# Later row finishing, packed products of C and B, and routing moved across the border of a selective scan and a mixture of experts

**Profiler page.** How to read it: one execution, slowest core, us unless ns; L and a number is a source line. 1 busy time by engine, 2 the same in 40 slices (tenths; PEclk the granted TensorE clock), 3 DMA queues, 4 the chain that set the end, 5 groups by cost and what they waited for, 6 DMA issues and landing times. The chain is left out here.

```text
span 808.0 us, 17676 instructions
## 1 busy us (share of the span) xinstructions
PE 736.7 (91%) x5898; PEld 638.5 (79%) x5899; DVE 533.9 (66%) x885; ACT 472.8 (59%) x961; POOL 495.4 (61%) x619
## 2 busy tenths in 40 slices
PE   7899899898998997998998875978999999999993
PEld 5767788787787776786777775968999999999992
DVE  6879988888988899899867974353433343333430
ACT  3878798698897987887955754312322333223320
POOL 2698788787877976998976665453333443334420
PEclk9699999899999997999958988899999999999997
DMA  8568743243323422642544349162112111111000
GB/s 287 178 222 276 240 123 108 66 148 109 108 86 99 133 76 86 112 117 86 108 77 60 135 139 309 34 30 62 54 42 60 38 40 53 42 55 50 25 8 1
DMA packets 44375, 82.47 MB, mean 102 GB/s; under 512 B 6280, under 2 KB 14733, under 8 KB 44304
## 3 DMA queue, kind: packets, MB, share of 16 engines
q1 hardware_dynamic: 38288, 68.95, 29.1%
q0 software_dynamic: 6016, 12.61, 6.6%
HBM read 70.38 MB, written 13.91 MB: 104 GB/s over the span
## 5 line engine op out<-in xcount | busy, mean ns | idle before, releaser
L593 POOL TENSOR_TENSOR w_sb<-w_sb,Csb 128x512 f32<-128x512 f32 x202 | 255.5, 1273 | 85.3 <-DVE w_sb L1135 78.7
L936 PE MATMUL WW<-b_sb,xin 64*128 64x130 f32 (+2 forms) x2304 | 214.8, 305 | 34.7 <-DVE w_sb L1135 18.7
L936 PEld LDWEIGHTS WW<-b_sb,xin 64*128 64x128 f32 x2304 | 178.6, 202 | 83.4 <-issue 41.9
L1135 DVE TENSOR_TENSOR_SCAN w_sb<-WW,hlast,w_sb 128x512 f32<-128x512 f32 x152 | 189.0, 1270 | 23.2 <-PE WW L936 22.9
L830 ACT ACTIVATE dt<-WW,b1c 128x128 f32<-128x128 f32 x312 | 89.0, 369 | 188.8 <-PE WW L1034 180.1
L759 ACT ACTIVATE w_sb<-dt,negA 128x512 f32<-128x512 f32 x256 | 170.6, 709 | 13.2 <-DVE w_sb L1135 9.5
L1050 PE MATMUL misc<-w_sb,dt 128*128 x624 | 145.2, 387 | 9.7 <-issue 9.7
L972 PE MATMUL YY<-sm,w_sb 128*128 128x128 f32 x1024 | 151.6, 296 | 0.0
L1050 PEld LDWEIGHTS misc<-w_sb,dt 128*128 128x128 f32 x624 | 118.4, 195 | 25.7 <-issue 10.4
L653 POOL DMA_INDIRECT y_out<-CbX,ocol x39 | 44.7, 1146 | 148.6 <-DVE CbX L1443 148.0
L972 PEld LDWEIGHTS YY<-sm,w_sb 128*128 128x128 f32 x1024 | 120.5, 150 | 16.4 <-issue 2.9
(11 more groups left out here) (211 smaller groups left out, 741.9 us busy)
## 6 DMA issues: line engine op xcount, KB each, us to landing
w_sb<-c_rows SPq DMA_DIRECT2D x86, 256.0 KB
CbX<-c_rows SPq DMA_DIRECT2D x42, 256.0 KB
w_sb<-w_in SPq DMA_DIRECT2D x20, 512.0 KB, 6.1
token_rows<-row SPq DMA_DIRECT2D x8, 1024.0 KB
w_sb<-w_in SPq DMA_DIRECT2D x24, 256.0 KB
xin<-x_in SPq DMA_DIRECT2D x8, 512.0 KB
w_sb<-x_in SPq DMA_DIRECT2D x7, 512.0 KB, 10.1
b_sb<-b_in SPq DMA_DIRECT2D x1, 780.0 KB, 7.2
```

What stands on the lines that cost most here:

```text
L593: eng.tensor_tensor(hc[g % NHC], hb_of(g), Csb[i % NCS][:, :], ALU.mult).then_inc(s_hcp, 1)
L936: return eng.matmul(to[:, a:a + width], x_rows[rows, k, h * P:(h + 1) * P], band[rows, k, at:at + width], start=start, stop=not start, ski ...
L1135: eng.tensor_tensor_scan(hb_of(g) if pooled(g) else w_of(g), w_of(g), A[g % NA], hlast[(q - 1) % 2][:, h * N + n:h * N + n + 1] if q % NC ...
```

**Starting point.**

| what | value |
|---|---|
| device time, median of 3 | 813.06 us (807.86 to 819.75) |
| the profiled execution's own time | 809.83 us |
| its span in the profile | 808.0 us |
| granted TensorE clock, mean | 0.936 of full speed |
| busy: TensorE, its weight loads | 736.7 us (91%), 638.5 us (79%) |
| busy: VectorE, ScalarE, GpSimd | 533.9 us (66%), 472.8 us (59%), 495.4 us (61%) |

**Computes.**

```python
x = x + attn(layernorm(x))          # x: 2 x 2048 x 256
x = x + ffn(layernorm(x))

def attn(x):                        # N = 16 states, rank 64
    B_t, C_t = x @ W_B.T, x @ W_C.T
    dt = softplus(x @ W_dt1.T @ W_dt2.T + b_dt2)
    A = -exp(log_A)
    A_bar = exp(dt[..., None] * A)
    B_bar = (A_bar - 1) / (A + 1e-8) * x[..., None] * B_t[:, :, None, :]
    h[t] = A_bar[t] * h[t-1] + B_bar[t];  y[t] = sum_n h[t] * C_t[t]
    return y + D_skip * x

def ffn(x):                         # 8 experts, 1024 hidden
    e = argmax(softmax(x @ Wr + br))
    return gelu(x @ W1[e] + b1[e]) @ W2[e] + b2[e]
```

**Patch.**

- `VECTOR_UNITS` of chunks 1 to 6 go from 1, 6, 11 to 5, 8, 12. `finish_rows`, the statistics of the second norm and their aggregation go one place later among the scans; with unit 1 now on GpSimd, two VectorE products fewer come ahead of them. In slot `n == 1` TensorE adds the last y of the chunk before ahead of making w.
- C·B rows sit 32 columns apart, so one transpose replaces four; the four products with `table_of_u` read four row groups, two and two in different banks. The router's product is made with the weights (32 columns) held and the tokens moving, in four column groups, then copied by ScalarE and transposed (`routeT`, `route`).
- Hops move between slots; `bcd` is issued in two parts.
- At the border: `choose(1)` goes from the last chunk's scans to after them, rank(6) and `place_tokens(1)` behind it; the last chunk's `xnr0`, `xnr1`, `routeT` and `route` are all issued ahead of `outputs(0)`; 12 `enlist` scatters come in step 0 (before: 4 in each of steps 0 to 2) and the last 4 in step 1 (before: step 2).
- At the start: constants are made in another order, and VectorE builds `table_of_u`.

```diff
-VECTOR_UNITS = [(1, 6, 9, 12)] + [(1, 6, 11)] * 6 + [(1, 4, 7, 10, 13)]
+VECTOR_UNITS = [(1, 6, 9, 12)] + [(5, 8, 12)] * 6 + [(1, 4, 7, 10, 13)]
...
-        at = {1: ("cbt", q), 3: ("xn0", q + 1), 4: ("xn1", q + 1), 5: ("bcd", q + 1), 6: ("brow", q + 1),
-              7: ("dt2_0", q + 1), 10: ("dt2_1", q + 1), 13: ("u01", q), 14: ("u23", q), 15: ("vlast", q + 1)}
+        at = {1: [("cbt", q)], 3: [("xn0", q + 1), ("xn1", q + 1)], 4: [("bcd_a", q + 1)], 5: [("bcd", q + 1)],
+              6: [("brow", q + 1)], 7: [("dt2_0", q + 1)], 10: [("dt2_1", q + 1), ("vlast", q + 1)], 13: [("u_a", q)],
+              14: [("u01", q), ("u23", q)]}
...
-TAIL = LATE
+TAIL = (("rank", BATCHES[1][1] - 1),) + LATE
...
-                if isinstance(t, int) and t < 3:
-                    if t == 0:
-                        eng.wait_ge(s_lists, 16)
-                    enlist(1, range(16 + 4 * t, 20 + 4 * t))
+                    eng.wait_ge(s_lists, 16)
+                    enlist(1, range(16, 28))
                 put(t, u)
-                if isinstance(t, int) and t == 2:
+                if isinstance(t, int) and t == 1:
                     enlist(2, range(28, NT))
...
+            def u_product(k, q):
+                at = spot("u23" if k % 2 else "u01", q)[:, k // 2 * D:(k // 2 + 1) * D]
+                return eng.matmul(at, cbt[CS * k:CS * k + N + 1, :], table_of_u[CS * k:CS * k + N + 1, :],
+                                  start=True, stop=True)
...
-                    for i in range(TI):
-                        mm = eng.transpose(to[0:N + 1, i * P:(i + 1) * P], cbrow[:, i, :], ident)
+                    mm = eng.transpose(to[:, 0:P], cbrow[:, :, :].rearrange("p i n -> p (i n)"), ident)
...
+                elif name == "routeT":
                     wait_read(eng, "xnr1", q)
-                    for i in range(TI):
-                        for h in range(KD):
-                            mm = eng.matmul(to[:, i * E:(i + 1) * E], xnrT[h][:, i * P:(i + 1) * P],
-                                            col("wr", h * E, (h + 1) * E), start=(h == 0), stop=(h == KD - 1))
+                    for h in range(KD):
+                        for i in range(TI):
+                            mm = eng.matmul(to[CS * i:CS * (i + 1), 0:P], col("wr", h * CS, (h + 1) * CS),
+                                            xnrT[h][:, i * P:(i + 1) * P], start=(h == 0), stop=(h == KD - 1))
...
+                    if n == 1:
+                        add_y(KD * m - 4)
+                        add_y(KD * m - 3)
                     make_w(m + 2, 0)
                     make_w(m + 2, 1)
-                    add_y(KD * m - 4)
-                    add_y(KD * m - 3)
+                    if n != 1:
+                        add_y(KD * m - 4)
+                        add_y(KD * m - 3)
...
+                if isinstance(t, int) and t == 0:
+                    for hop in TAIL[0:5]:
+                        fill(*hop)
+                outputs(t, u)
                 if isinstance(t, int) and t == 1:
-                    fill("xnr1", NQ - 1)
-                outputs(t, u)
-                if isinstance(t, int) and t == 0:
-                    fill("xnr0", NQ - 1)
-                if isinstance(t, int) and t == 1:
-                    fill("route", NQ - 1)
-                if isinstance(t, int) and t == 2:
                     fill("rank", NQ - 1)
...
-                        if (j, gap) in ((4, 1), (5, 1)):
-                            finish_rows(q - 1, j - 4)
-                        if (j, gap) in ((6, 1), (7, 1)):
-                            ln2_stats(j - 6, q - 1)
-                        if (j, gap) == (8, 1):
+                        if (j, gap) in ((5, 1), (6, 1)):
+                            finish_rows(q - 1, j - 5)
+                        if (j, gap) in ((7, 1), (8, 1)):
+                            ln2_stats(j - 7, q - 1)
+                        if (j, gap) == (9, 1):
                             aggregate(1, q - 1)
...
-                    if last and (j, gap) in ((27, 0), (27, 1), (28, 0), (29, 0)):
-                        choose(1, 2 * j + gap - 54 - int(j == 29))
...
-            place_tokens(1)
+            for part in range(4):
+                choose(1, part)
             q = NQ - 1
             for i in range(2):
                 finish_rows(q, i)
             for i in range(2):
                 ln2_stats(i, q)
             aggregate(1, q)
+            place_tokens(1)
...
-                    if isinstance(t, int) and t == 2:
-                        for part in range(4):
-                            choose(2, part)
                     copy_xT(t + 2, (u + 2) % 4)
+                if isinstance(t, int) and t == 0:
+                    logits(NQ - 1)
+                    for part in range(4):
+                        choose(2, part)
...
                 finish(t, u, r)
                 if isinstance(t, int) and t == 1:
-                    logits(NQ - 1)
+                    place_tokens(2)
                 if isinstance(t, int) and t == 2:
-                    place_tokens(2)
                     last_table()
```

More of the change, by code:

```diff
@@ L42 @@
 CBD = 2 * N + R
+CS = 32
 MT = ROWS // P + E - 1
@@ L49 @@
 EPS = 1e-5
-SMALL = dict(ident=P, logA=KD * N, wr=KD * E, wcd=KD * CBD, wdt2=D, skip=D, band=HALF + 1, last=1,
+SMALL = dict(ident=P, logA=KD * N, wr=KD * CS, umask=1, wcd=KD * CBD, wdt2=D, skip=D, band=HALF + 1, last=1,
              b1=E * KH, tri=P, e_less8=E, e_base=E, tok0=NT, j128=32, tile_no=MT, br=E)
@@ L65 @@
 ODD = ("u01", "xn0", "bcd", "dt2_0", "dt2_1", "rank")
-UNEVACUATED = ("u01", "u23", "route", "rank", "lists")
-LATE = (("xnr0", NQ - 1), ("xnr1", NQ - 1), ("route", NQ - 1), ("rank", NQ - 1), ("lists", 1))
+PARTS = ("bcd_a", "u_a")
+UNEVACUATED = ("u01", "u23", "route", "rank", "lists", "turn") + PARTS
+LATE = (("xnr0", NQ - 1), ("xnr1", NQ - 1), ("routeT", NQ - 1), ("route", NQ - 1), ("rank", NQ - 1), ("lists", 1))
 def hops(q):
     if q + 1 < NQ:
-        at = {1: ("cbt", q), 3: ("xn0", q + 1), 4: ("xn1", q + 1), 5: ("bcd", q + 1), 6: ("brow", q + 1),
-              7: ("dt2_0", q + 1), 10: ("dt2_1", q + 1), 13: ("u01", q), 14: ("u23", q), 15: ("vlast", q + 1)}
+        at = {1: [("cbt", q)], 3: [("xn0", q + 1), ("xn1", q + 1)], 4: [("bcd_a", q + 1)], 5: [("bcd", q + 1)],
+              6: [("brow", q + 1)], 7: [("dt2_0", q + 1)], 10: [("dt2_1", q + 1), ("vlast", q + 1)], 13: [("u_a", q)],
+              14: [("u01", q), ("u23", q)]}
         if q:
-            at |= {8: ("xnr0", q - 1), 9: ("xnr1", q - 1), 11: ("route", q - 1)}
+            at |= {8: [("xnr0", q - 1)], 9: [("xnr1", q - 1)], 11: [("routeT", q - 1)], 12: [("route", q - 1)]}
         if q == BATCHES[0][1] + 1:
-            at |= {0: ("rank", BATCHES[0][1] - 1)}
+            at |= {0: [("rank", BATCHES[0][1] - 1)]}
     else:
-        at = {1: ("cbt", q), 3: ("u01", q), 4: ("u23", q), 6: ("lists", 0), 8: ("xnr0", q - 1), 9: ("xnr1", q - 1),
-              10: ("route", q - 1), 13: ("turn", 0), 15: ("rank", 6)}
+        at = {1: [("cbt", q)], 3: [("u_a", q)], 4: [("u01", q), ("u23", q)], 6: [("lists", 0)],
+              8: [("xnr0", q - 1)], 9: [("xnr1", q - 1)], 10: [("routeT", q - 1)], 11: [("route", q - 1)],
+              13: [("turn", 0)]}
     return at
-TAIL = LATE
+TAIL = (("rank", BATCHES[1][1] - 1),) + LATE
 HOP, BANK, BEFORE, READ = {}, {}, {}, {}
@@ L88 @@
 _on = [None, None, None]
-for _hop in ([(name, 0) for name in FIRST] + [x for q in range(NQ) for _, x in sorted(hops(q).items())]
+for _hop in ([(name, 0) for name in FIRST] + [x for q in range(NQ) for _, some in sorted(hops(q).items()) for x in some if x[0] not in PARTS]
              + list(TAIL)):
@@ L232, in build @@
         brow = [sb(f"brow{b}", [P, TI, 2 * N])[:, :, :] for b in range(B)]
-        cbrow = sb("cbrow", [P, TI, N + 1])
+        cbrow = sb("cbrow", [P, TI, CS])
         blast = sb("blast", [P, N])
@@ L246, in build @@
         z = [sb(f"z{h}", [P, TC]) for h in range(KD)]
-        cbt = z[0][0:N + 1, :]
+        cbt = z[0][:, 0:P]
+        routed = z[1][:, 0:P]
         row = sb("row", [P, TI, 2 * D])
+        invA4 = row[:, 0, 0:KD * P].rearrange("p (h k n) -> p h k n", h=KD, n=CS)
         xnrTs = sb("xnrT", [P, KD * TC])
@@ L349, in build @@
         s_skip = sem("u_table_ready")
+        s_ua = sem("u_of_tiles_0_1")
         s_R = sem("band_ready")
@@ L511, in _ @@
         def _(eng):
+            eng.memset(ones_bf[:, :], 1.0).then_inc(s_pconst, 1)
+            eng.memset(zeros, 0.0).then_inc(s_pconst, 1)
             eng.memset(mhalf[:, :], -0.5).then_inc(s_pconst, 1)
@@ L514, in _ @@
             eng.memset(zero[:, :], 0.0).then_inc(s_pconst, 1)
-            eng.memset(ones_bf[:, :], 1.0).then_inc(s_pconst, 1)
-            eng.memset(zeros, 0.0).then_inc(s_pconst, 1)
+            eng.memset(row[:, 0, 0:KD * P], 0.0).then_inc(s_pconst, 1)
+            eng.memset(cbrow[:, :, :], 0.0).then_inc(s_pconst, 1)
+            eng.memset(farf, FAR).then_inc(s_far, 1)
```

(132 more changed lines are left out.)

**After the run.** New time over old: 0.9674, so faster.

The kernel after takes 786.18 us (median of 5, 781.21 to 788.36) against 810.32 us before (5 runs): ratio 0.9674, 95% interval 0.963 to 0.9719 (the two medians alone give 0.970). The profiled execution took 781.21 us, its span is 779.1 us. Some executions of a kernel are slowed at a lower mean clock; the times and ratios of the experiments leave these out and say how many executions they keep.

The account below looks back on a forecast made before the run. The prediction took VectorE to set the pace in the scans, with TensorE nearly full. Finishing 6, choice 2 and gather 2 us sum to 10 us, from 813 to 803 us; range 790 to 814 in 8 of 10 cases.

Parts of the forecast that it names:

- the stand of VectorE before the finishing: Scans: VectorE's wait for the last y transposes, 11.3 us over seven times; finishing later should take away most of it.
- I count 6 of the 11 us as gained: Scans: finishing a chunk's rows later removes most of VectorE's 11.3 us wait; TensorE's small slack limits the gain to 6 us.
- close behind: Scans: VectorE sets the pace, busy 88.11 of 100 us, with TensorE close behind at 93.65.
- The packed transposes and products relieve TensorE by under a microsecond a chunk, and that only makes the 6 us possible.: Scans: packing relieves TensorE by under a microsecond a chunk, with no gain counted beyond making the 6 us possible.
- At the border ... 2 us: Border: the choice of batch 1 leaves the last scans, estimated at 2 us gained.
- 2 us gained: Border: 12 scatters in one row delay the gathers of tiles 4 and 5, but the last-ending gather comes earlier: 2 us.
- the idle stretch: Before the first output product (weights land at 503.38, start 504.75): routing hops put ahead fit, if barely, and gain nothing.
- The forecast's way to 818 us: First output product some 6 us late, tile 4's gather stalls TensorE another 8.76 us, scans gain little: about 818 us.

**Why the time fell by 3.3% and not by the 1.2% forecast.**

The forecast was 803 us, 790 to 814; the measured 786.18 us lies below that range. The direction was right, and the stand of VectorE before the finishing was named rightly as what goes away. What failed are two terms of the sum that were mis-sized, and one that was counted but not shown.

1. **"I count 6 of the 11 us as gained" by the later finishing.** The term measured some 16 us. With the row finishing alone changed, two executions took 791.0 us against 807.0 before, and the scans ended 20.2 us earlier in the profile. The stand of 11.3 us went almost wholly (to 0.4), and VectorE's wait for w fell with it by 11.6 us (31.4 to 19.8), which the sum had left out although it was the largest of VectorE's waits. The forecast let VectorE set the pace with TensorE "close behind"; but before, in 100 us of scans, TensorE was the busier, 93.65 us to 88.11. One border shows that both lost: VectorE stood 1.62 us for y, TensorE then 2.25 us for VectorE, and came back slower, w in 2.05 us for 1.61 and y in 1.97 for 1.09. That TensorE's loss comes back as VectorE's wait for w is argued: the next such wait behind this border came only at 214.68 us, 13.5 us later. Of the 31.4 us, 2.8 lay in or right behind a stretch of 24 us at half clock, inside a chunk, so not all of the 11.6 us need be the finishing's.

2. **"The packed transposes and products relieve TensorE by under a microsecond a chunk, and that only makes the 6 us possible."** They relieve it by 2.1 us a chunk (4.71 to 2.58), the router's product most in one piece (1.85 to 0.64 + 0.27). The sum gave them nothing of their own; with the packing alone the kernel took 797.87 us, ratio 0.987 (0.983 to 0.991), about 10 us less, with the stands before the finishing left at 12.0 us. It works through the other wait, that of the scans for w, which fell from 31.4 to 16.7 us; of that, the waits right behind the router's product give 6.6 us (8.3 to 1.7). A second way is possible and not tested. In three traces with the old router's product (the kernel before, with the finishing alone changed, and with useless products added) the clock fell to 0.50 right behind it in 4 of 21 chunks, in the trace before for 24 us; behind the new one it did so in none of 28 chunks of four traces.

3. **"At the border ... 2 us" for the choice moved out of the last scans, "2 us gained" for the earlier gather.** Neither is shown in the time. With the border put back the kernel took a ratio of 0.9653 (0.9612 to 0.9694) where the whole change has 0.9674 (0.963 to 0.9719). In the profiles the scans end 4.3 us earlier by the moved choice, and 3.1 us of that are lost behind them. Two steps of the forecast fail there. The routing chain ahead of the first output product does not fit into the idle stretch: that product starts 14.3 us after the first read of the last rows (472.87 - 458.57; before 12.3). And the gathers cost more, not less: TensorE stood 9.6 us for them (8.6 + 1.0), before 5.8, and after the stand of 8.6 us it made its product in 5.19 us instead of 3.46. Waits for the gather in `mag`, before and then after, and the chain after (start us, us, what):

```profile
PE YY L1015 <- DMA mag<-token_rows,gcol: 5.8, 2, 4.1
...
PE YY L1042 <- DMA mag<-token_rows,gcol: 8.6, 1, 8.6
```

```profile
469.81 1.51 PE YY L923 x16
471.35 0.28 ACT z L721
...
498.65 0.96 POOL lists L609
499.93 0.53 issue
500.66 8.98 DMA mag<-token_rows,gcol
509.69 0.69 PE YY L1042 x2
510.56 5.19 PE misc L1077 x16
...
519.53 3.46 PE misc L1077 x16
```

The forecast's way to 818 us had that stall in it; 818 is 803 + 6 + 8.76, which keeps the whole forecast gain although it lets the scans gain little. Here the stall of a gather did come, 8.6 us, and the scans gained far more than it cost.

The main cause of the measured outcome is thus two changes in the scans: the later finishing (about 0.980 alone, from two executions) and the packed products (0.987 alone). Their product, 0.967, is the ratio of the whole change, 0.9674. That agreement may be chance: the two together without the moved slots, the border and the start were not run. Taken out of the whole, each costs more than it gives alone: with the finishing put back the ratio was 0.9948 (0.9914 to 0.9982), with the packing undone 0.9967 (0.9924 to 1.001). What is left then includes the moved slots, two hops in one slot among them. With the finishing put back that rest is slower than the packing alone, 0.9948 to 0.987 (on two chips), so there it seems to cost something. That the moved slots only pay with short products and a late finishing fits, but the slots were not tried by themselves, so why the parts do not come apart evenly stays open.

The Trainium skill, TensorEngine Tiling, section "Performance Considerations", names the router's step: where the moving side is narrow, swap it with the held side and tile columns. The trace agrees in kind: moving 128 columns a product against held weights of 32 takes 0.64 us where 8 columns a product took 1.85 us. The same page's section "PSUM Bottleneck" in the Trainium skill says that tiling does not speed the reading out of PSUM. Here the swap adds a read, ScalarE's copy of 0.28 us; on TensorE the transposition behind it (0.27 us) leaves 0.94 us of the 1.21 us gained.

**What to carry to other kernels.**

Where two engines feed each other and both are near 90% busy, add up every wait between them, in both directions, ahead of counting slack: here a stand of one was followed by a stand of the other, and relief on either side paid. Price small products by their own rows, not by their columns: the router's eight products of 8 columns (1.85 us) cost more than a unit of w (1.61 us). And test the parts of a change both alone and taken out, since the two need not give the same size.

**What the hardware showed that was not expected.**

- After a stand of TensorE of only 2.25 us its products ran at half speed: the y transposes took 1.97 us instead of 1.09, and the granted clock of the records fell to means of 0.54 and 0.50 (202 to 204 and, at the next border, 258 to 260 us), the lower of its two levels (1.2 of 2.4 GHz). After stands of 0.94 us they took 1.06. The length of the stand alone does not decide. With the finishing put back, w behind a stand of 2.25 us took 1.61 us; in the kernel after, w behind one of 1.25 us took 2.44 us; and before, the clock fell behind the router's product with no stand at all and stayed at 0.50 while TensorE was busy 21.77 of 22 us. The Trainium skill, TensorE: Matmul & The Clock Gate, section "The HAM clock gate", says that being throttled is the default and activity releases it. The trace agrees at the border, where useless products in the gap kept w at 1.61 and y at 1.09 us; in those 22 busy microseconds it does not.
- A product of 128 x 128 in f32 with nothing to wait for costs 0.235 us (the 14 useless ones in the gap took 3.29 us, each shown as two instructions).
- The table products, 17 rows deep, in two row groups and two banks took 0.70 us instead of 1.13 for a pair, 1.6 times as fast and not twice.
